# A gated scan kernel: scanning -log a, wider exponentials, and the cast of h given to a DMA queue

## The edit

The r sigmoid is written in f32 into `ub`, VectorE multiplies it by -8 log sigmoid(log_a) per feature and clips it into `r16`, so that the scan sums w = -log a itself. The exponentials then have one scale for all features and run on four feature tiles at once; the floor on w (`floor_w`, before the exponential) takes the place of the minimum on its result (`min_s`). The square roots of a chunk move from the next chunk's start to the end of its own. The cast of h to bf16 becomes a DMA from GpSimd's queue, except for the last chunk. Around the change from the first to the second phase several operations change place or engine.

```diff
+            def cast_h_dma(c, hf):
+                on.wait_ge("hs", 8 * c + 4 * hf + 4)
+                if c >= 1:
+                    on.wait_ge("po", 8 * c)
+                fs = slice(4 * hf, 4 * hf + 4)
+                g.dma_start(hb[:, fs, :], gb[:, fs, :]).then_inc(S["hbd%d" % hf], 16)
...
+                if c >= 1:
+                    cast_h_dma(c - 1, 0)
+                    cast_h_dma(c - 1, 1)
                 if c + 1 < NCH:
                     halo(c + 1)
...
                 if c == LAST - 1:
                     q_scale(0)
-                    ln3_rstd(0)
                 if c == LAST:
...
                     weight("fk", "w_fk")
-                    weight_fv(fva, 0, "w_fva")
+                    ln3_rstd(0)
                     on.wait_ge("pi", 8 * NCH)
                     weight("fr", "w_fr")
+                    weight_fv(fva, 0, "w_fva")
+                    q_scale(1)
                     on.wait_ge("hs", 8 * NCH)
                     weight_fv(fvb, 4, "w_fvb")
-                    q_scale(1)
...
             def sig_r(c, m):
                 on.wait_ge("pr", 8 * c + m + 1)
                 if c >= 1:
-                    on.wait_ge("us", 8 * c)
-                    on.wait_ge("es", 8 * c)
-                a.activation(r16[:, m, :], bank(m), AF.Sigmoid, bias=col(V_WRB, m), scale=1.0
+                    on.wait_ge("sqrt", 2 * c)
+                a.activation(ub[:, m, 1:CH + 1], bank(m), AF.Sigmoid, bias=col(V_WRB, m), scale=1.0
                              ).then_inc(S["sgr"], 1)
...
-            def exp_s(c, m):
-                on.wait_ge("uc", 2 * c + m // 4 + 1)
-                a.activation(ub[:, m, 1:CH + 1], r16[:, m, :], AF.Exp, bias=0.0,
-                             scale=lcol[:, 1, m:m + 1]).then_inc(S["es"], 1)
-
-            def exp_g(c, m):
-                on.wait_ge("dl", 2 * c + m // 4 + 1)
-                if c >= 1:
-                    on.wait_ge("hb", 2 * c)
+            def exp_s(c, hf):
+
+                on.wait_ge("uc", 2 * c + hf + 1)
+                on.wait_ge("fl", 2 * c + hf + 1)
+                fs = slice(4 * hf, 4 * hf + 4)
+                a.activation(ub[:, fs, 1:CH + 1], r16[:, fs, :], AF.Exp, bias=0.0, scale=-2.0
+                             ).then_inc(S["es"], 1)
+
+            def exp_g(c, hf):
+                on.wait_ge("dl", 2 * c + hf + 1)
+                if c >= 1:
+                    on.wait_ge("hbd%d" % hf, 16 * c)
                     on.wait_ge("hc", c)
-                a.activation(gb[:, m, :], dq[:, m, :], AF.Exp, bias=0.0,
-                             scale=lcol[:, 0, m:m + 1]).then_inc(S["eg"], 1)
+                fs = slice(4 * hf, 4 * hf + 4)
+                a.activation(gb[:, fs, :], dq[:, fs, :], AF.Exp, bias=0.0, scale=-1.0
+                             ).then_inc(S["eg"], 1)
...
+            def norm3_first(s):
+
+                on.wait_ge("rs3", 1)
+                on.wait_ge("tr1%d" % s, 16 * (NCH - 1))
+                a.activation(n3[:, s, :], X[0][:, s, :], AF.Identity, bias=nb3[:, s:s + 1],
+                             scale=rs3[:, s:s + 1]).then_inc(S["n30"], 1)
...
             for c in range(NCH):
-                if c >= 1:
-                    for hf in range(2):
-                        sqrt(c - 1, hf)
                 for m in range(KC):
                     sig_r(c, m)
+                if c == LAST:
+                    for s in range(SUB):
+                        square_x2(0, s)
                 for m in range(KC):
-                    if m == 4 and c >= 1:
-                        for hf in range(2):
-                            cast_h(c - 1, hf)
+                    if m == 4 and c == LAST:
+                        for s in range(SUB):
+                            norm3_first(s)
...
                 elif c < LAST:
-                    for m in range(4):
-                        evict_xc(c + 1, m)
-                        exp_s(c, m)
-                    for m in range(4, KC):
-                        evict_xc(c + 1, m)
-                    for m in range(4, KC):
-                        exp_s(c, m)
-                    for s in range(SUB):
-                        if c == LAST - 1:
-                            evict_o(c - 1, s)
-                            square_x2(0, s)
-                        else:
-                            exp_g(c, 2 * s)
-                            exp_g(c, 2 * s + 1)
-                            evict_o(c - 1, s)
-                    if c == LAST - 1:
-                        for m in range(KC):
-                            exp_g(c, m)
+                    exp_s(c, 0)
+                    exp_g(c, 0)
+                    evict_o(c - 1, 0)
+                    exp_s(c, 1)
+                    exp_g(c, 1)
+                    evict_o(c - 1, 1)
+                    sqrt(c, 0)
+                    evict_o(c - 1, 2)
+                    sqrt(c, 1)
+                    evict_o(c - 1, 3)
...
-            def scan_r(c, m):
+            def scan_w(c, m):
 
                 on.wait_ge("sgr", 8 * c + m + 1)
-                v.tensor_single_scalar(r16[:, m, :], r16[:, m, :], lcol[:, 2, m:m + 1], ALU.min
-                                       ).then_inc(S["cl"], 1)
+                if c >= 1:
+                    on.wait_ge("es", 2 * c)
+                v.tensor_scalar(r16[:, m, :], ub[:, m, 1:CH + 1], lcol[:, 0, m:m + 1], -LOG_CLIP,
+                                ALU.mult, ALU.min).then_inc(S["cl"], 1)
...
+            def floor_w(c, hf):
+
+                on.wait_ge("us", 8 * c + 4 * hf + 4)
+                v.tensor_single_scalar(r16[:, 4 * hf:4 * hf + 4, :], r16[:, 4 * hf:4 * hf + 4, :], W_MIN, ALU.max
+                                       ).then_inc(S["fl"], 1)
...
-            def min_s(c, hf):
-                on.wait_ge("es", 8 * c + 4 * hf + 4)
-                v.tensor_single_scalar(ub[:, 4 * hf:4 * hf + 4, 1:CH + 1],
-                                       ub[:, 4 * hf:4 * hf + 4, 1:CH + 1], 1.0 - 1e-6, ALU.min
-                                       ).then_inc(S["mn"], 1)
...
                 if c >= 1:
-                    if c == LAST:
-                        for s in range(SUB):
-                            norm3(0, s)
                     for hf in range(2):
                         mul_u(c - 1, hf)
                     for m in range(KC):
                         scan_h(c - 1, m)
                     carry_h(c - 1)
-                    if c == LAST:
-                        shift_diff(0)
                 for m in range(KC):
-                    scan_r(c, m)
+                    scan_w(c, m)
                     if m == 3:
                         steps(c, 0)
-                        carry_r(c, 0)
+                        carry_w(c, 0)
+                        floor_w(c, 0)
                         mul_t(c, 0)
                     if m == 6:
                         mul_t(c, 1)
                 if c == LAST:
+                    shift_diff(0)
                     mix_k(0)
                 steps(c, 1)
-                carry_r(c, 1)
+                carry_w(c, 1)
+                floor_w(c, 1)
...
-                min_s(c, 0)
                 if c + 2 < NCH:
                     for s in range(SUB):
                         ln1_norm(c + 2, s)
-                min_s(c, 1)
```

More of the change, by code:

```diff
@@ L27 @@
 LOG_CLIP = float(np.log(np.float32(1e-7)))
+W_MIN = float(-0.5 * np.log1p(-1e-6))
 WNAMES = ("wr", "wi", "ow", "fr", "fk", "fv")
@@ L48 @@
     "ev1", "sgr", "sgi", "xc", "es", "eg", "sqrt", "hb", "oe", "sqo", "sqq",
-    "sx", "rl", "sgf", "sv", "n4",
-    "bn", "bna", "ln1", "cl", "us", "dl", "uc", "t", "mn", "u", "hs", "hc", "q",
+    "sx", "rl", "sgf", "sv", "n4", "n30",
+    "hbd0", "hbd1",
+    "bn", "bna", "ln1", "cl", "us", "dl", "uc", "t", "fl", "u", "hs", "hc", "q",
     "x2", "n3", "dd", "xkm", "xk", "xrm", "xr", "fh", "ka", "v", "y",
@@ L83, in build_nc @@
         vecs = sb("vecs_sb", [128, NV], F32)
-        lcol = sb("lcol", [128, 4, KC], F32)
+        lcol = sb("lcol", [128, 3, KC], F32)
+        cap = sb("cap", [128, 1], F32)
         constvals = [LN_EPS, 1.0, 1.0 / D]
@@ L196, in transpose_t3 @@
                 for s in range(SUB):
-                    on.wait_ge("n3", SUB * c + s + 1)
                     if c >= 1:
+                        on.wait_ge("n3", SUB * (c - 1) + s + 1)
                         on.wait_ge("fh", c)
                     else:
+                        on.wait_ge("n30", s + 1)
                         on.wait_ge("hl1", NCH)
@@ L246, in sync_program @@
                 load_X(1, s)
-            on.wait_ge("hb", 2 * NCH)
+            on.wait_ge("hb", 2)
             for s in range(SUB):
@@ L360, in gpsimd_program @@
             g.memset(mhalf[:, :], -0.5)
+            g.memset(cap[:, :], 80.0)
             g.memset(ln1F[:, :, HALO - 3:HALO], 0.0)
@@ L515, in tensor_program @@
                     on.wait_ge("w_ow", 16)
-                    on.wait_ge("hb", 2 * c)
+                    on.wait_ge("hbd0", 16 * c)
+                    on.wait_ge("hbd1", 16 * c)
```

(105 more changed lines are left out.)

## What the kernel has to compute

```python
x1 = layernorm(x)
xc = causal_depthwise_conv(x1, 4 taps) + bias
r, i = sigmoid(xc @ Wr.T + br), sigmoid(xc @ Wi.T + bi)
a = sigmoid(log_a) ** (8 * r)
b = sqrt(clip(1 - a * a, 1e-6)) * (i * xc)
log_A = clip(cumsum(log(clip(a, 1e-7))), -80)      # along the tokens
h = exp(log_A) * cumsum(b * exp(-log_A))
x = x + layernorm(rmsnorm(h @ out_w.T))
# second block, on layernorm(x) and its predecessor token
xr, xk = mu_r * x + (1 - mu_r) * x_prev, mu_k * x + (1 - mu_k) * x_prev
x = x + layernorm(sigmoid(xr @ W_r.T) * (relu(xk @ W_k.T) ** 2 @ W_v.T))
```

## The kernel as it stood

| what | us |
|---|---|
| time, median of 3 runs (lowest, highest) | 816.06 (814.97, 816.12) |
| the profiled execution's own time | 815.08 |
| its span on the slowest core | 813.5 |
| TensorE matmul busy | 745.3 (92%) |
| VectorE busy | 632.5 (78%) |
| ScalarE busy | 565.7 (70%) |
| GpSimd busy | 219.5 (27%) |
| start of the r gate of chunk 1, 2, 3, 4 | 69.06, 120.28, 168.78, 219.71 |
| start of the r gate of chunk 5, 6, 7 | 265.04, 318.42, 363.55 |
| start of the second phase's first product | 415.40 |

### Its profile

One profiled execution on the slowest core, in us unless ns is written; L12 is line 12 of the kernel. 1 busy time (PEld: TensorE's weight loads), 2 busy tenths in 40 slices (PEclk: granted clock), 3 DMA queues, 4 the chain that ended last, 5 costly groups with the idle time before them and its releaser, 6 DMA issues.

```text
span 813.5 us, 12420 instructions; the slowest of 8 cores (805.8 to 813.5 us)
## 1 busy us (share of the span) xinstructions
PE 745.3 (92%) x3680; PEld 335.9 (41%) x3744; DVE 632.5 (78%) x926; ACT 565.7 (70%) x794; POOL 219.5 (27%) x422
## 2 busy tenths in 40 slices
PE   5797989898999979998979969999999999999994
PEld 4443434343444434443434424344444444444442
DVE  5658997979989997995989596786768778686624
ACT  4568777897978889788868647586763748554434
POOL 3101000010100103001000157374554737543413
PEclk8798999999999989999989988888888899999998
DMA  7998509057170533528965946466382645705112
GB/s 164 201 206 168 117 1 259 1 132 232 26 233 2 170 89 85 175 65 229 158 171 139 289 143 167 143 146 217 104 230 81 141 171 139 224 1 156 53 52 104
DMA packets 94851, 113.58 MB, mean 140 GB/s; under 512 B 65856, under 2 KB 69952, under 8 KB 94784
## 3 DMA queue, kind: packets, MB, share of 16 engines
q1 hardware_dynamic: 86448, 100.20, 42.7%
q0 software_dynamic: 8336, 12.58, 10.4%
HBM read 76.06 MB, written 33.55 MB: 135 GB/s over the span
## 4 chain that ended last, share of the span: by engine, by line
PE 48%; DVE 20%; issue 15%; ACT 9%; DMA 4%; POOL 3%; DVEq 1%; ACTq 0%; POOLq 0%; SPq 0%
PE PS L447 31%; PE PS L533 13%; DVE gb L905 7%; DMA w_a<-wr 3%; PE PS L420 3%; DVE dq L874 3%; ACT gb L609 2%; DVE ub L866 2%; DVE r L860 2%; ACT dq L617 2%; ACT junk L573 2%; DVE bnst L841 1%; ACT tb L588 1%; POOL tmp L283 1%; DMA xin<-x 1%
## 5 line engine op out<-in xcount | busy, mean ns | idle before, releaser
L533 PE MATMUL PS<-xc,w_a 128*128 128x512 bf16 x502 | 124.6, 411 | 13.1 <-DVE ob L997 7.1
L420 PE MATMUL PS<-xc,w_a 128*128 128x512 bf16 x502 | 115.3, 389 | 7.6 <-ACT xc L596 6.6
L447 PE MATMUL PS<-w_c,hb 128*128 128x512 bf16 x497 | 113.1, 385 | 7.8 <-ACT xc L596 6.3
L420 PE MATMUL PS<-xc,w_b 128*128 128x512 bf16 x504 | 113.2, 383 | 4.3 <-ACT r L581 3.8
L866 DVE TENSOR_TENSOR_SCAN ub<-r,ub,lcol 128x512 f32<-128x512 bf16 x64 | 82.2, 1284 | 7.5 <-DVE r L860 1.7
L533 PEld LDWEIGHTS PS<-xc,w_a 128*128 128x128 bf16 x512 | 53.1, 104 | 83.6 <-issue 51.7
L420 PEld LDWEIGHTS PS<-xc,w_a 128*128 128x128 bf16 x512 | 51.0, 100 | 70.7 <-issue 13.5
L573 ACT ACTIVATE junk<-ob 128x1024 bf16<-128x1024 f32 x32 | 33.5, 1047 | 66.3 <-DVE ob L997 66.2
L447 PEld LDWEIGHTS PS<-w_c,hb 128*128 128x128 bf16 x512 | 50.1, 99 | 71.2 <-issue 14.6
L420 PEld LDWEIGHTS PS<-xc,w_b 128*128 128x128 bf16 x512 | 50.1, 99 | 66.5 <-issue 8.3
L294 POOL TENSOR_SCALAR tmp<-mv 128x2 f32<-128x2 f32 x16 | 8.0, 501 | 256.9 <-DVE mv L844 256.7
(11 more groups left out here) (128 smaller groups left out, 1231.6 us busy)
## 6 DMA issues: line engine op xcount, KB each, us to landing
xin<-x SPq DMA_DIRECT2D x44, 512.0 KB, 7.0
qt<-y SPq DMA_DIRECT2D x32, 512.0 KB, 4.5
y<-ob SPq DMA_DIRECT2D x31, 512.0 KB, 4.0
y<-ob SPq DMA_DIRECT2D x7, 2048.0 KB, 11.9
ub<-x SPq DMA_DIRECT2D x12, 512.0 KB, 6.9
gb<-x SPq DMA_DIRECT2D x8, 512.0 KB, 9.3
w_a<-wr POOLq DMA_DIRECT2D x2, 1024.0 KB, 21.2
w_b<-wi POOLq DMA_DIRECT2D x2, 1024.0 KB, 30.2
```

The source lines that it names most:

```text
L420: mm = pe.matmul(bank(m), wsb[name][:, k, m * 128:(m + 1) * 128], xc[:, k, :], start=(k == 0), stop=(k == KC - 1))
L447: mm = pe.matmul(bank(j), act[:, k, s * 128:(s + 1) * 128], rhs(k)[:, half * 512:(half + 1) * 512], start=(k == 0), stop=(k == KC - 1))
L533: mm = pe.matmul(bank(m), wsb["fk"][:, k, m * 128:(m + 1) * 128], xk[:, k, :], start=(k == 0), stop=(k == KC - 1))
```

## On the chip

Run time went up by 3.1%.

With the change the kernel takes 841.02 us, median of 4 runs (839.92 to 841.72), against 815.62 us (814.97 to 816.12) for the kernel before: a ratio of 1.0311, 95% interval 1.0293 to 1.0328. It is 25.4 us slower.

| stretch | before, us | after, us | difference |
|---|---|---|---|
| start to the r gate of chunk 7 | 363.55 | 360.70 | -2.85 |
| from there to the first product of the second phase | 51.85 | 71.21 | +19.36 |
| from there to the same product of chunk 1 | 65.61 | 72.77 | +7.16 |
| from there to the end of the span | 332.49 | 333.72 | +1.23 |
| span | 813.5 | 838.4 | +24.90 |

What follows compares the result with a forecast made beforehand. VectorE and ScalarE's 48.5 us circle was taken to bound the first phase; 9 to 12 us there and about half of 10 at the change of phases, partly returning as waits, were summed to 13: 803 us, range 790 to 817.

Steps and rivals of the forecast that it cites:

- the circle of VectorE and ScalarE: First phase, one chunk's square root to the next: 48.5 us through VectorE and ScalarE, setting the pace instead of TensorE's 45.6.
- The gain of 9 to 12 us there: First phase: net saving of about 1.5 to 2 us a chunk on VectorE and ScalarE, six times.
- price of the wide exponential: ScalarE, first phase: each of four wide exponentials priced as the root of the same size, 1.90 us.
- that of the floor: VectorE, ahead of the exponentials: two floors a chunk, an estimated 0.8 us each, as added cost.
- 3.7 was forecast: ScalarE, each first-phase chunk: exponentials fall from 10.3 to 7.6 us, and the root passes one eviction, about 1 us.
- The change of phases should give back 5 us: Chunk 7 to second phase: 10 us lost; quicker chunk 6 and normalization on ScalarE return about half.
- The strongest way to the other side: First phase: transposes and cast hold the convolution 3 us longer per chunk, seven times; about 825 us; slower 0.18.

## Review

### Why the prediction was wrong

I forecast 803 us (790 to 817) and a chance of 0.75 for faster; it took 841.02, against 815.62 before.

The main cause: the new order at the change of phases lets the four DMA transposes that feed the second phase run beside 5 MB of weight loads (fk, fr and half of fv, the second phase's weights) instead of ahead of them. Before, they were issued at 372.5 us and took 5.6 us; with the change they were issued at 389.7, took 32.6, and TensorE waited 29.0 us for the first mix, VectorE's blend of each token with its predecessor, instead of 5.4. With 3 of the 5 MB held back until the transposes had landed, that wait fell to 8.7 us and the kernel to 820.97 us, ratio 1.0105 instead of 1.0311: two thirds of the loss hang on that collision. The same was shown the other way round: with the old order put back but the release of the transposes left behind the casts on GpSimd, so that they again met the loads, the kernel took 861.75 us with a wait of 50.4 us; with that release alone moved ahead it took 828.09 us and the wait was 5.3.

The other third of the loss lies in the first two chunks of the second phase, which take 71.4 and 54.5 us instead of 66.0 and 50.2 (medians of the eight cores). With the old order put back they took 65.7 and 49.2 us, and the second took 49.9 with the transposes released early as well; with the new order kept and only the cast given back to ScalarE it took 54.6. So at least the second chunk's part, some 4 us, comes from the new order of work too.

- **What sets the pace in the first phase.** I said the circle of VectorE and ScalarE, not TensorE. The traces bear that out: after the change, too, the chain of waits from chunk 2's square root to chunk 3's runs through VectorE and ScalarE alone, 48.39 us of it against 48.49, and TensorE's products of a chunk take the same 45.6 us as before.
- **The gain of 9 to 12 us there.** Mis-sized: the r gate of chunk 7 starts 2.85 us earlier. The price of the wide exponential was right (1.90 us) and that of the floor nearly (0.69 us measured, 0.8 forecast), but a cost was left out: the clip now reads f32 and takes 0.47 us instead of 0.34, 1.0 us a chunk, in front of the exponentials. On the chain above, the part from VectorE's last step to the square root fell from 14.3 to 12.0 us, 2.3 where 3.7 was forecast, and VectorE's part rose from 34.2 to 36.4, 2.2 where two floors of 0.8 were forecast. The convolution's waits for transposes that GpSimd releases only behind the casts, 15.8 us over the phase, did not decide it: with the cast back on ScalarE they were gone, and a chunk took 48.2 us against 47.9 (medians of the cores; 48.6 before).
- **The change of phases should give back 5 us.** This is the step that failed, in its sign: "A quicker chunk 6, and normalization on ScalarE, should give back about half." I looked at which engine does the work and not at when the transposes behind it go out. The diff had it: the squares come after chunk 7's r sigmoids, the deviations after fk's load on GpSimd. The trace before had it too, with the transposes through at 378.1 us, the moment at which fk's load goes out.
- **The strongest way to the other side.** I named transposes held by traffic, with the right sign, but put it in the convolution of each chunk and blamed the cast. So the right side was luck. Its sum, 825, was 16 us short, and does not follow from its terms: 816 and seven times 3 us, less about 5 for the change of phases, is 832. There the traffic cost little, and I had priced the cast too high: 2 MB against a load that took 18.1 us, where that load counts 2,048 KB and the two casts of a chunk 512 KB each, which land in 4.8 us. With the cast back on ScalarE the kernel still took 841.74 us.
- **The evictions behind ScalarE's squares.** Not foreseen: 10.7 us of waiting before the products of fv, because the squares ahead of the evictions wait for a load. With the evictions put first the wait fell to 1.3 us, but the ratio was 1.0316; other waits took its place, in the chunk behind.

What stays open is which of the moved operations costs the last 1% or so. With the loads held back the kernel is still 1.05% slower than before, all of it in the first two chunks of the second phase (71.9 and 54.6 us), with waits there for fr, for ScalarE's evictions behind the squares and for its relu; they were not taken apart. A kernel with the collision and these waits all removed was not run.

### What to carry to other kernels

When work moves from one engine to another or behind another instruction, ask first when the DMAs that it releases will go out, and what else is in flight at that time: here 17 us of delay met 5 MB of loads and became a wait of 29 us. A transfer on the critical path belongs ahead of bulk loads that nobody needs yet, and its release ahead of any issue that waits on another engine's queue. And a release that comes earlier is not better by itself: the halo copied ahead of the casts sent the transposes into a store and the casts at once, and the kernel's ratio went from 1.0311 to 1.0484.

### What the runs showed of the hardware

- Four transposes of 128 x 1024 bf16 landed in 3.1 to 4.3 us each when released ahead of the weight loads, and took up to 31.5 us beside 5 MB of them. fk's load suffered little: it took 21.0 us to land beside the transposes in the changed kernel, 19.7 in the kernel before and 20.4 where the transposes had gone ahead; it took 24.6 where transposes and all loads went out within 2 us.
- Right behind a store of 2 MB the four transposes of a chunk of the first phase took 13.1 us with no casts by DMA in the kernel (14.3 in the kernel before), and 28.6 with two casts in flight as well; the casts then landed in 15.2 us.
- A cast of h from f32 to bf16 by GpSimd's queue, within SBUF, landed in 4.8 us in the median, 9.8 at the longest, and GpSimd spent 0.57 us on its issue. ScalarE took 1.92 us for the same half.
- The halo copy on GpSimd took 1.16 us in the changed kernel, where it follows the issue of a cast, and mostly 0.29 us before; copied ahead of the casts it took mostly 0.21. No run looked for the reason.
